# Routing 4096 tokens to experts in four segments of 8 tiles, not two of 16

### Which function is being tuned?

```python
def _route(x_flat, router_w, bias):
    logits = x_flat.astype(jnp.float32) @ router_w.T           # 16 experts
    scores = jax.nn.sigmoid(logits)
    s = scores + bias[None, :]
    sg = s.reshape(-1, NG, EPG)                                 # 4 groups of 4
    group_score = jax.lax.top_k(sg, 2)[0].sum(-1)
    gidx = jax.lax.top_k(group_score, TKG)[1]                   # 2 groups kept
    gmask = jnp.sum(jax.nn.one_hot(gidx, NG, dtype=jnp.float32), axis=1) > 0
    emask = jnp.repeat(gmask, EPG, axis=1)
    masked = jnp.where(emask, s, -1.0)
    topk_idx = jax.lax.top_k(masked, K)[1]                      # 4 experts
    tw = jnp.take_along_axis(scores, topk_idx, axis=1)
    tw = tw / (tw.sum(-1, keepdims=True) + 1e-20)
    tw = tw * SCALE
    return (topk_idx, tw)
...
combine = (jax.nn.one_hot(topk_idx, E, dtype=tw.dtype) * tw[..., None]).sum(1)
h = jnp.einsum('td,edf->etf', x, gate_w)
u = jnp.einsum('td,edf->etf', x, up_w)
y = jnp.einsum('etf,efd->etd', jax.nn.silu(h) * u, down_w)
routed = jnp.einsum('etd,te->td', y, combine)
sh = jax.nn.silu(x @ sh_gate_w) * (x @ sh_up_w) @ sh_down_w     # shared experts
return (routed + sh).reshape(hidden_states.shape)
```

### What was edited?

The number of segments goes from 2 to 4, so that each has 8 tiles instead of 16. Every operation of the choice of experts is made on half as many elements and twice as often. VectorE's program places one tile of the shared experts after every 8 steps of the choice instead of every 4, so six tiles go with each segment (24 in all) instead of ten (20 in all), and 8 tiles remain after the last segment instead of 12. ScalarE's and TensorE's programs follow that order. Two segments share a bank of PSUM for logits and ranks, and the totals per class move to the transposes' bank.

```diff
-SEGS = 2
+SEGS = 4
 SEG = TILES // SEGS
...
         def ps_logit(s):
-            return ps_lr[:, s, 0:SEG * MOE_E].rearrange("p (j e) -> p j e", e=MOE_E)
+            at = s // 2 * SEG * MOE_E
+            return ps_lr[:, s % 2, at:at + SEG * MOE_E].rearrange("p (j e) -> p j e", e=MOE_E)
 
         def ps_rank(s):
-            at = SEG * MOE_E
-            return ps_lr[:, s, at:at + SEG * CLASSES]
-
-        ps_total = ps_lr[:, SEGS - 1, 0:TILES * CLASSES]
+            at = SEGS // 2 * SEG * MOE_E + s // 2 * SEG * CLASSES
+            return ps_lr[:, s % 2, at:at + SEG * CLASSES]
+
+        ps_total = ps_t[:, 0, 0:TILES * CLASSES]
...
             for s in range(SEGS):
-                for i in range(0, TOPK, 4):
-                    topk(s, i, i + 4)
+                for i in range(0, TOPK, 8):
+                    topk(s, i, i + 8)
                     shared(done, done + 1)
                     done += 1
                 classes(s)
...
             copy_logitT(GROUPS - 1)
-            sigmoid(0)
-            shared(0, 4)
-            sigmoid(1)
-            shared(4, TILES)
+            done = 0
+            for s in range(SEGS):
+                sigmoid(s)
+                shared(done, 6 * s + 2)
+                done = 6 * s + 2
+            shared(done, TILES)
             copy_actT(TILES - 1)
...
             transpose_logits(GROUPS - 1)
-            shared(0, 9)
-            rank_tokens(0)
-            shared(9, 19)
-            rank_tokens(1)
-            shared(19, TILES)
+            done = 0
+            for s in range(SEGS):
+                shared(done, 6 * s + 5)
+                rank_tokens(s)
+                done = 6 * s + 5
+            shared(done, TILES)
             transpose_act(TILES - 1)
```

### What did one profiled run look like?

The page is one execution under the profiler, slowest core; times in us unless marked ns, Lnnn a source line. Parts: engine busy times, 40 slices in busy tenths (PEclk is TensorE's granted clock), DMA queues, the critical chain, the costliest instruction groups (busy, mean ns, idle before and its releaser), DMA issues. The chain is left out here.

```text
span 1577.9 us, 36386 instructions
## 1 busy us (share of the span) xinstructions
PE 1369.9 (87%) x10678; PEld 1156.9 (73%) x10678; DVE 971.3 (62%) x3990; ACT 790.6 (50%) x1899; POOL 608.8 (39%) x905
## 2 busy tenths in 40 slices
PE   6799999997966569999949999999997666899995
PEld 5577777775945458888838888888886355788884
DVE  6466766765757525555547777777775763455554
ACT  2277777775262124444416666666665622344441
POOL 2177777774242412222215444444443233011111
PEclk9899999998587779999969999999998878999998
DMA  4399200001130100010021111111110000000014
GB/s 138 99 296 275 71 0 0 0 1 52 45 101 14 36 20 24 26 28 27 22 77 48 42 45 40 45 42 42 45 40 21 1 31 31 19 28 26 26 28 117
DMA packets 100939, 81.58 MB, mean 52 GB/s; under 512 B 9932, under 2 KB 88463, under 8 KB 100576
## 3 DMA queue, kind: packets, MB, share of 16 engines
q1 hardware_dynamic: 95034, 68.82, 16.3%
q0 software_dynamic: 4416, 9.58, 1.8%
q10 hardware_dynamic: 1382, 1.83, 0.4%
HBM read 22.67 MB, written 40.75 MB: 40 GB/s over the span
## 5 line engine op out<-in xcount | busy, mean ns | idle before, releaser
L909 DVE SCALAR_TENSOR_TENSOR moe_block_act<-banks,moe_taken,moe_block_gated 128x128 f32<-128x128 f32 x592 | 167.0, 344 | 187.0 <-ACT moe_block_gated L953 179.5
L938 POOL DMA_INDIRECT y_rows<-moe_block_y,moe_taken x74 | 71.3, 963 | 385.7 <-ACT moe_block_y L963 385.7
L1228 POOL TENSOR_TENSOR attn_z<-attn_top,attn_z 128x256 f32<-128x256 f32 x256 | 155.3, 615 | 60.8 <-DVE attn_top L1175 60.8
L1175 DVE CUSTOM_DVE_ANT_0 attn_z<-banks,rel_bias 128x128 f32<-128x128 f32 (+1 forms) x512 | 148.5, 352 | 42.2 <-PE banks L1323 40.8
L953 ACT ACTIVATE moe_block_gated<-banks 128x512 f32<-128x512 f32 x148 | 88.5, 598 | 160.3 <-PE banks L994 160.3
L1010 PE MATMUL banks<-moe_down,moe_block_actT 128*128 x1184 | 156.3, 275 | 0.0
L1647 POOL TENSOR_TENSOR ret_rotated<-ret_turned 128x512 f32<-128x512 f32 x64 | 82.1, 1283 | 188.9 <-DVE ret_turned L1593 188.9
L1010 PEld LDWEIGHTS banks<-moe_down,moe_block_actT 128*128 128x128 f32 x1184 | 143.8, 192 | 0.3
L992 PE MATMUL banks<-moe_hi,moe_block_x_hi 128*128 x296 | 131.1, 443 | 1.5 <-DVE moe_block_x_lo L899 1.5
L1690 ACT ACTIVATE ret_normed<-banks,ret_head_shift,ret_head_rstd 128x128 f32<-128x128 f32 x256 | 96.2, 456 | 53.4 <-DVE ret_head_shift L1617 53.4
L1261 ACT ACTIVATE attn_prob<-banks 128x384 f32<-128x384 f32 x256 | 119.0, 491 | 7.3 <-PE banks L1333 2.4
(11 more groups left out here) (263 smaller groups left out, 3708.3 us busy)
## 6 DMA issues: line engine op xcount, KB each, us to landing
slots<-moe_pad SPq DMA_DIRECT2D x12, 2304.0 KB, 19.9
ret_twins<-ret_twins SPq DMA_DIRECT2D x256, 64.0 KB, 2.0
moe_taken<-slots SPq DMA_DIRECT2D x74, 72.0 KB, 1.8
moe_back<-y_rows SPq DMA_DIRECT2D x16, 256.0 KB, 5.0
moe_stage<-in_moe_w SPq DMA_DIRECT2D x4, 576.0 KB, 6.1
bias_reversed<-scratch SPq DMA_DIRECT2D x1, 2048.0 KB, 9.8
out<-x_res SPq DMA_DIRECT2D x8, 256.0 KB, 4.3
ret_stage<-in_ret_w SPq DMA_DIRECT2D x16, 96.0 KB, 2.1
```

What stands on the lines that cost most here:

```text
L909: last = dve.scalar_tensor_tensor(act_f[:, i, at], ps_u[:, i, at], taken[:, b % RB, column:column + 1], gated[:, i, at], ALU.mult, ALU.mult)
L1175: last = dve.tensor_tensor_reduce(out=z[:, s, cols], in0=ps_s[:, i, cols], in1=bias, scale=1.0, scalar=-3.0e38, op0=ALU.add, op1=ALU.max, ...
L1228: pool.tensor_tensor(z[:, s, P:WIDTH], top[:, s, 1:2].to_broadcast([P, WIDTH - P]), z[:, s, P:WIDTH], ALU.subtract).then_inc(shifted1, 1)
```

### How fast was the old version?

| | |
|---|---|
| time, median of 3 runs | 1572.27 us (1571.34 to 1572.92) |
| profiled execution, its own time | 1579.65 us |
| its span in the profile | 1577.9 us |
| PE busy | 1369.9 us (87%) |
| DVE busy | 971.3 us (62%) |
| ACT busy | 790.6 us (50%) |
| POOL busy | 608.8 us (39%) |
| row scatters (L679), both stages | 64, 975 ns each |
| first and last start of a row scatter | 502.1 us and 1327.5 us |

### What did the forecast say?

VectorE's work plus the tail of shared tiles was taken to bound the routing; 15 + 2.5 - 7 - 4 gave about +6 us in each of two stages, drawn in to +10 us: 1582 us, 8 in 10 between 1565 and 1595.

### What happened to the run time?

New time over old: 0.9945, so faster.

The changed kernel took 1569.36 us (median of 37 runs, 1561.57 to 1581.81), the kernel before 1578.29 us in the runs beside it (37 runs, 1571.3 to 1591.85). The ratio is 0.9945 with a 95% interval of 0.9926 to 0.9964, so it is faster by 0.55%; I had forecast 0.6% slower. The profiled execution of the kernel after has a span of 1567.4 us, 10.5 us less than before.

A forecast was written before the change was run, and what follows sets the result against it.

The forecast's parts named there:

- The halved operations and the moved tiles: VectorE's routing work: 15 us of steps and 2.5 us of waits added, 7 us saved by moving shared tiles, per stage.
- 15 us of added steps: VectorE's own steps in a stage's routing: four segments cost 56 us where two cost 41 us.
- 2.5 us of a second wait for rank matmuls: VectorE in the routing: the 2.8 us wait for the rank matmuls comes twice, 2.5 us more a stage.
- about 2 us for moving four shared tiles into the segments: VectorE's segments: four shared tiles from the tail cost about 2 us there, so 7 us are saved net.
- about 9 us saved in the tail: Tail after the last segment: four shared tiles leave it, where a group of four runs in 9.3 us.
- The scatters' cost: Second segment beside the scatters: 8 us of slowed work, as much in the tail; bursts of 8 save 4 us.
- the strongest way to the other side: Short scatter bursts remove nearly all slowed work; each stage gains 3 us, kernel 1566 us; faster by over 0.2%: chance 0.20.

### Why was the prediction wrong?

I forecast 1582 us with a range of 1565 to 1595 us, and slower with a chance of 0.65. The kernel took 1569.36 us, inside the range, but it became 0.55% faster (ratio 0.9945, 0.9926 to 0.9964). In what follows the routing runs from VectorE's first step of the choice of experts to the last group of shared experts added to x, and its tail is the part after the last row number.

**Main cause.** The change is faster because it halves the bursts of indirect scatters that GpSimd issues beside the routing, not because of anything in the routing's own work. In bursts of 16 the scatters cost the routing 17.6 and 17.4 us in the two expert stages; in bursts of 8 they cost it 3.1 and 1.1 us. This is the difference between each kernel and the same kernel with its scatters held back until the routing was over, each read from one profiled execution. Against that gain of 14.5 and 16.3 us stands a loss of 9.0 and 11.7 us from the finer split, its shorter tail counted in. The net is 5.5 and 4.6 us a stage. Put together again in bursts of 16, with four segments kept, the routing took 116.4 us instead of 97.9 us, and the kernel was 2.0% slower than before (1.0197). With two segments kept and only the bursts broken after 8, it was 0.8% faster (0.9917).

**The halved operations and the moved tiles: right.** I estimated 15 us of added steps, 2.5 us of a second wait for rank matmuls, and about 2 us for moving four shared tiles into the segments, against about 9 us saved in the tail: a net loss of 10.5 us. With the scatters held back, VectorE's own steps grew by 16.0 and 16.6 us, its waits for rank matmuls by 0.9 and 1.9 us, the time of the shared tiles inside the segments by next to nothing (-0.2 and +0.1 us), and the tail shrank by 7.7 and 6.9 us: 9.0 and 11.7 us. The steps' share is visible in single rows: a step on 256 elements takes 0.43 us, on 128 elements 0.29 us. The Trainium skill says this too ("VectorE: DVE Perf Modes", section "The TRN2 errata — SBUF-src ops pay a fixed extra latency per instruction"): for an fp32 tensor_tensor add of N elements it gives (N + 151)/0.96 ns. By that formula I estimate 424 and 291 ns for the two sizes; the trace agrees, with 0.42 to 0.43 and 0.29 us. The tail's 9 us were taken from a group of four tiles that took 9.28 us in the kernel before, under a granted clock of 0.71. With no scatters before it the clock was 1.00 and such a group took 7.11 us.

**The scatters' cost: the step that failed.** I saw that the second segment of before took 37 us where the first took 26 us, and put 8 us of it down to the scatters, with as much in the tail: 16 us a stage. Against the run with the scatters held back it is 17.6 and 17.4 us, of which 6.0 and 6.9 us lie before the last row number and the rest in the tail. Then I let bursts of 8 save 4 us of that, as an estimate with no row behind it. They saved 14.5 and 16.3 us. The timeline of the kernel before had the answer. In the first 12 us of a burst TensorE ran 35 instructions, against 39 with no scatter beside it; in the next 8.4 us it ran 10 against 30. A burst of 8 scatters ends after 10 us. A part of the 17.6 us goes with the clock, which was 0.50 to 0.56 from 560.5 to 570 us, after TensorE had stood idle for 6.4 us: 2.2 us in the one group of four tiles. I named the end of the slowed work as the strongest way to the other side, with a gain of 3 us a stage and 1566 us for the kernel. By my own terms, with all 16 us gone, it would have been 5.5 us a stage, and 5.5 and 4.6 us were measured. I gave a faster kernel a chance of 0.20. It deserved the larger part.

**What of the cause stays open.** Shown is that the number of scatters in one unbroken run decides, with the scatters themselves, their bytes and their pace within a run unchanged. What stops the engines is not shown. With four segments and bursts of 16, VectorE's steps that wait for a semaphore of VectorE itself started 0.7 us apart at the end of a burst instead of 0.2 to 0.3 us, while steps without a wait kept their 0.1 us. That hints at the semaphore hand-over and not at execution, but it is not the rule: in the kernel before, 17 to 18 us into a burst, such steps followed each other as usual, 0.45 us apart for steps of 0.42 us. A strict limit of time isn't the whole of it either: with two segments and bursts of 8, single waits of 6.7 and 4.5 us without a visible releaser were left, which began 5 and 7 us into a burst. Two things don't fit what is seen. The first is the loading of instructions: in the kernel before, from 551 to 565 us, the profile shows no packet of the instruction queues, and the engines stood still all the same. The second is a delay that the Trainium skill describes ("SBUF — State Buffer", its note on the trap called "DVE blocks DMA"), in which VectorE holds back GpSimd's descriptor writing. That is the opposite direction. Here GpSimd kept its 1.26 us, at most 1.5 us, from scatter to scatter, and VectorE, ScalarE and TensorE waited.

### What carries over to other kernels?

When GpSimd issues many indirect DMAs beside other engines' work, compare the other engines' busy time early and late in a burst. If it falls, break the burst or pace it with waits on the other engines' progress. That alone, a few lines on GpSimd, made this kernel 0.8% (a pause after 8) and 1.6% (paced) faster, with none of the 9 to 12 us a stage that splitting the vector work costs. Whether pacing beats the pause is not shown: their intervals overlap (0.9883 to 0.9951 and 0.9792 to 0.9895). Take the price of moved work from a stretch that the disturbance doesn't reach, as a lower clock can outlast it. And where a trace shows slowed work, look at when within the disturbance it occurs before scaling it with the disturbance's length.

### What did the runs show of the hardware?

- Indirect scatters of 128 rows were issued every 1.26 us (at most 1.5 us) at 49 to 62 GB/s and a DMA share under 0.2. In the first 12 us of a burst TensorE ran 35 instructions, against 39 with no scatter beside it. After that TensorE, ScalarE and VectorE waited 3 to 9 us at a time, until about the end of the burst.
- In the kernel with four segments and bursts of 16, dependent steps on VectorE were then handed over every 0.7 us and once after 1.4 us, independent ones after 0.1 us. In the kernel before, dependent steps of 0.42 us kept their usual 0.45 us, 17 to 18 us into a burst.
- After TensorE had stood idle for 6.4 us, its granted clock was 0.50 (560.5 to 567 us). A group of four shared tiles took 9.28 us at a mean clock of 0.71 and 7.11 us at 1.00.
- 32 scatters in two bursts of 16 cost the routing beside them 17.6 us in the first stage with two segments and 21.6 us with four; why more with four is not shown.
